# A recommender tower: gathers of one field for 128 samples, five fields of a tile by lookup, a ring of 32 row slots

## The diff under test

- A gather takes one field of the 128 samples of a tile. Before, it took 128 consecutive (sample, field) pairs, so that a copy out of PSUM had to be cut at the samples' borders into up to three copies.
- Three fields are looked up in the first tile and five in each later one: 78 in all, and 434 gathers. The five tables come in ten half-table loads through two buffers, and each half is split into three bf16 parts after one of the first ten units of gathered rows.
- The row slots are a ring of 8 units of 4 slots, with no border between tiles. A unit is gathered when the one 8 before has been turned.
- The PSUM ring has two buffers. All 512 product matmuls of a tile run in one stretch (`dots`) after its last unit, into a PSUM tensor of their own, and VectorE transposes them from there; the copies through `blocks` are gone.
- The ids for the lookups come by DMA, broadcast to 125 partitions as integers in SBUF, and VectorE's comparisons read them there. Before, TensorE turned them into PSUM. There is one one-hot buffer instead of two.
- The tiles are unrolled; there is no loop. The products of a tile are put in order and stored with its own small DMA.

```diff
-HOT = 2
-HOTS = (2, 1)
-HOTS_FIRST = (0, 2)
-HOTS_LAST = (2, 0)
+HOT = 5
+HG = 3
 PARTS = 3
-RING = 3
+RING = 2
+ROW_UNITS = 8
+HIDDEN = 512
...
+def hots(t):
+    return 3 if t == 0 else HOT
+def schedule(t):
+    order = "c0 c1 c2 c3 c4 c5 c6 h0 c7 d" if t == 0 else "c0 h0 c1 f c2 1 c3 h1 c4 2 c5 3 c6 d"
+    return [(x[0], int(x[1:] or 0)) for x in order.split()]
+def units(t, kind, n_fields):
+    h = hots(t)
+    if kind == "h":
+        return [range(a, min(a + HG, h)) for a in range(0, h, HG)]
+    return [range(a, min(a + FG, n_fields)) for a in range(h, n_fields, FG)]
 def slot_order(table_rows):
-    by_size = sorted(range(len(table_rows)), key=lambda f: (table_rows[f], -f))
+    by_size = sorted(range(len(table_rows)), key=lambda f: (table_rows[f], f))
     hot = sorted(by_size[:HOT])
     return hot + [f for f in range(len(table_rows)) if f not in hot]
...
+        rows = [sb(f"rows{r}", [P, FG, D]) for r in range(ROW_UNITS)]
...
+        parts = sb("parts", [VP, PARTS, HOT, VC, D], BF16)
+        hot_ids = [sb(f"hot_ids{u}", [VP, HOT, P], I32) for u in range(2)]
+        one_hot = sb("one_hot", [VP, VC, HOT, P], BF16)
...
+        ring_ps = [psum(f"ring_ps{k}", [P, DC, FG, P]) for k in range(RING)]
+        dots_ps = psum("dots_ps", [P, SQ, N])
...
+        def split_after(t, kind, k):
+            if kind != "c":
+                return []
+            n = cold_no[t, k]
+            return [n] if n < LOADS else []
...
+            def load_hot_ids(t):
+                sp.dma_start(hot_ids[t % 2][:].rearrange("p h s -> p (h s)"),
+                             ids_hot[t:t + 1, :].to_broadcast([VP, HOT * P])).then_inc(hot_ids_landed[t % 2], 16)
+            def load_table(j):
+                if j > 1:
+                    sp.wait_ge(parts_made_dve, 2 * (j - 1))
+                sp.dma_start(loaded[j % 2][:], table_of(j)).then_inc(table_landed[j % 2], 16)
+            sp.dma_start(ids_all[:, 0:1, :], ids_cold[:, 0:1, :]).then_inc(ids_landed[0], 16)
+            sp.dma_start(starts_sb[:], starts).then_inc(ids_landed[0], 16)
+            sp.dma_start(ids_all[:, 1:, :], ids_cold[:, 1:, :]).then_inc(ids_landed[1], 16)
+            for j in range(2):
+                load_table(j)
+            for t in range(2):
+                load_hot_ids(t)
+            for j in range(2, 6):
+                load_table(j)
...
+            for n, (t, k) in enumerate(cold):
+                if k == 0 and t < 2:
+                    pool.wait_ge(rows_known, t + 1)
+                if n >= ROW_UNITS:
+                    before = cold[n - ROW_UNITS]
+                    pool.wait_ge(ring_ready, DC * (use_no[before[0], "c", before[1]] + 1))
+                for a, f in enumerate(units(t, "c", N)[k]):
+                    pool.indirect_dma_start(
+                        rows[n % ROW_UNITS][:, a, :], None, table,
+                        bass.IndirectOffsetOnAxis(ap=rows_all[:, t, f:f + 1], axis=0),
+                    ).then_inc(rows_landed[n % ROW_UNITS], 16)
...
+            def ring_free(use, c):
+                if use >= RING:
+                    pe.wait_ge(ring_moved[c], use + 1 - RING)
+            def turn(t, k):
+                use, n = use_no[t, "c", k], cold_no[t, k]
+                pe.wait_ge(rows_landed[n % ROW_UNITS], landed_count(n))
                 for c in range(DC):
+                    ring_free(use, c)
+                    for a in range(len(units(t, "c", N)[k])):
+                        last = pe.transpose(ring_ps[use % RING][:, c, a, :], rows[n % ROW_UNITS][:, a, c * P:(c + 1) * P], ident[:])
+                    last.then_inc(ring_ready, 1)
...
+            def look_up(t, k):
+                use = use_no[t, "h", k]
+                pe.wait_ge(one_hot_made, made_by(t, k))
+                if t < 2:
+                    pe.wait_ge(parts_made_dve, 4 * (units(t, "h", N)[k][-1] + 1))
+                for c in range(DC):
+                    ring_free(use, c)
+                    for a, h in enumerate(units(t, "h", N)[k]):
+                        for v in range(VC):
+                            for x in range(PARTS):
+                                last = pe.matmul(ring_ps[use % RING][:, c, a, :], parts[:, x, h, v, c * P:(c + 1) * P],
+                                                 one_hot[:, v, h, :], start=(v == 0 and x == 0),
+                                                 stop=(v == VC - 1 and x == PARTS - 1))
+                    last.then_inc(ring_ready, 1)
+            def dots(t):
+                for moved in ring_moved:
+                    pe.wait_ge(moved, uses_before(t + 1))
+                if t:
+                    pe.wait_ge(squared, 2 * t)
+                for g in range(SQ):
                     for c in range(DC):
                         for q in range(Q):
+                            x = turned[:, c, g * Q + q, :]
+                            last = pe.matmul(dots_ps[q * SQ:(q + 1) * SQ, g, :], x, x, start=(c == 0), stop=(c == DC - 1))
+                last.then_inc(dots_ready, 1)
...
+        def move_turned(eng, copy, c, t, kind, k):
+            use, slots = use_no[t, kind, k], units(t, kind, N)[k]
+            eng.wait_ge(ring_ready, DC * use + (1 + c))
+            copy(turned[:, c, :, slots[0]:slots[-1] + 1],
+                 ring_ps[use % RING][:, c, 0:len(slots), :].rearrange("p f s -> p s f")).then_inc(ring_moved[c], 1)
...
+            def make_one_hot(t, k):
+                h = units(t, "h", N)[k]
+                dve.wait_ge(hot_ids_landed[t % 2], 16 * (t // 2 + 1))
+                for v in range(VC):
+                    last = dve.tensor_scalar(one_hot[:, v, h[0]:h[-1] + 1, :], hot_ids[t % 2][:, h[0]:h[-1] + 1, :],
+                                             row_no[:, v:v + 1], None, ALU.is_equal)
+                last.then_inc(one_hot_made, 1)
+            def split(j):
+                dve.wait_ge(parts_made_act, 2 * j + 1)
+                dve.tensor_tensor(loaded[j % 2][:], loaded[j % 2][:], part(0, j), ALU.subtract).then_inc(parts_made_dve, 1)
+                dve.wait_ge(parts_made_act, 2 * j + 2)
+                dve.tensor_tensor(part(2, j), loaded[j % 2][:], part(1, j), ALU.subtract).then_inc(parts_made_dve, 1)
+            def square(t):
+                dve.wait_ge(dots_ready, t + 1)
+                if t:
+                    dve.wait_ge(pairs_picked[0], t)
+                    dve.wait_ge(pairs_picked[1], t)
+                for rows_j in (slice(0, HALF), slice(HALF, N)):
+                    dve.transpose(squares[:, rows_j.start * N:rows_j.stop * N].rearrange("p (j i) -> p j i", i=N),
+                                  dots_ps[:, :, rows_j].rearrange("p s j -> p j s")).then_inc(squared, 1)
+                if t:
+                    dve.wait_ge(feat_ready, t)
+                else:
+                    dve.wait_ge(dense_landed, 16)
+                dve.tensor_copy(picked[:, F1 - ND:], dense_sb[:, t, :]).then_inc(dense_put, 1)
+                dve.wait_ge(squared, 2 * t + 2)
+                pick(dve.tensor_copy, 1).then_inc(pairs_picked[1], 1)
...
+            make_one_hot(0, 0)
+            for t in range(TILES):
+                if t == 1:
+                    make_one_hot(1, 1)
+                for kind, k in schedule(t):
+                    if kind in "ch":
+                        move_turned(dve, dve.tensor_copy, 0, t, kind, k)
+                        for j in split_after(t, kind, k):
+                            split(j)
+                    if kind == "h" and t + 1 < TILES and not (t == 0 and k):
+                        dve.wait_ge(ring_ready, DC * use_no[t, "h", k] + DC)
+                        make_one_hot(t + 1, k)
+                    if kind == "3":
+                        move_y(t - 1)
+                    if kind == "d":
+                        square(t)
```

More of the change, by code:

```diff
@@ L73, in pick_order @@
             order.append(row(j, j + k) if j + k < n else row(j + k - n, j + 1))
[L74 to L93, removed]
@@ L96, in hots_of @@
-def hots_of(tile, n_tiles):
-    return hots(tile < 2, tile >= n_tiles - 2, tile % 2)
-def lay_out_ids(ids, fields):
[L104 to L118, removed]
-    begin = np.concatenate([[0], np.cumsum(table_rows)])
[L120 to L124, removed]
+    order += [n * (n - 1) // 2 + d for d in range(n_dense)]
@@ new lines, in pick_order, with first_rows @@
+    rows = np.array(order).reshape(-1, P).T
+    columns = np.arange(HIDDEN).reshape(P, -1).T.reshape(-1)
+    return rows[:, :, None], columns[None, None, :]
+def lay_out_ids(ids, fields):
+    of_tile = ids[:, fields].reshape(-1, P, len(fields))
+    gathered = of_tile.transpose(1, 0, 2).reshape(-1, P)
+    looked_up = of_tile[:, :, :HOT].transpose(0, 2, 1).reshape(-1, P)
+    return np.ascontiguousarray(np.concatenate([gathered, looked_up]), dtype=np.int32)
+def first_rows(_, table_rows, fields):
+    begin = np.concatenate([[0], np.cumsum(table_rows)])
+    return np.tile(begin[fields], (P, 1)).astype(np.int32)
```

(191 more changed lines are left out.)

287 lines of the change are left out of this document (83 added, 204 removed).

## The computation

```python
e = jnp.stack([tbl_0[ids[:, 0]], ..., tbl_31[ids[:, 31]]], axis=1)   # (2048, 32, 256)
iu, ju = jnp.triu_indices(32, k=1)
z = jnp.einsum('bnd,bmd->bnm', e, e)[:, iu, ju]                     # (2048, 496)
h = jnp.concatenate([z, dense_ctx], axis=1)                         # (2048, 512)
h = jnp.maximum(h @ W_top1 + b_top1, 0.0)                           # 512 -> 512
h = jnp.maximum(h @ W_top2 + b_top2, 0.0)                           # 512 -> 256
y = h @ W_top3                                                      # 256 -> 1
```

## The kernel as it stood

| | before |
|---|---|
| median of 3 runs | 643.84 us |
| profiled execution, its own time / span | 647.01 / 644.9 us |
| TensorE busy (matmul) | 459.4 us, 71% |
| TensorE granted clock, mean | 0.847 of full |
| GpSimd busy | 471.8 us, 73% |
| VectorE / ScalarE busy | 221.3 / 155.8 us |
| software DMA queue, share of the 16 engines | 34.9% |
| chain that ended last, largest shares | GpSimd 64%, issue 23%, TensorE 10% |

### Profiler output for the unedited kernel

One profiled execution on the slowest core, in us unless ns is written; L12 is line 12 of the kernel. 1 busy time (PEld: TensorE's weight loads), 2 busy tenths in 40 slices (PEclk: granted clock), 3 DMA queues, 4 the chain that ended last, 5 costly groups with the idle time before them and its releaser, 6 DMA issues.

```text
span 644.9 us, 25081 instructions
## 1 busy us (share of the span) xinstructions
PE 459.4 (71%) x11152; PEld 420.6 (65%) x11152; DVE 221.3 (34%) x617; ACT 155.8 (24%) x534; POOL 471.8 (73%) x497
## 2 busy tenths in 40 slices
PE   1448679587497866978579686878759785884666
PEld 0348669476497856967478575877649674874656
DVE  1255143332424323243423514244242433422212
ACT  1242213122122320323104221132212231221211
POOL 6787777777777777777777777777777777777750
PEclk9958969888887876979779888889778898887887
DMA  4663333333333333333333333343333333333330
GB/s 116 195 186 103 106 108 110 108 109 107 107 109 106 107 108 110 108 109 107 105 109 106 108 108 109 110 107 107 106 107 108 109 110 107 109 106 107 107 90 2
DMA packets 28893, 70.20 MB, mean 109 GB/s; under 512 B 11579, under 2 KB 12347, under 8 KB 28539
## 3 DMA queue, kind: packets, MB, share of 16 engines
q0 software_dynamic: 23520, 64.26, 34.9%
q1 hardware_dynamic: 5270, 4.31, 2.2%
HBM read 68.52 MB, written 0.01 MB: 106 GB/s over the span
## 4 chain that ended last, share of the span: by engine, by line
POOL 64%; issue 23%; PE 10%; DMA 2%; DVE 0%; POOLq 0%; ACT 0%; SPq 0%; DVEq 0%
POOL rows L338 64%; PE ring_ps L358 3%; PE ring_ps L405 2%; PE ring_ps L385 2%; DMA rows<-in_table,rows_now 2%; PE ring_ps L482 1%; PE feat_ps L439 1%; PE ring_ps L490 0%; DMA starts_sb<-in_starts 0%; PE feat_ps L429 0%; POOLq L152 0%; DVE squares L634 0%; POOLq L268 0%; PE ring_ps L474 0%; ACT blocks L555 0%
## 5 line engine op out<-in xcount | busy, mean ns | idle before, releaser
L338 POOL DMA_INDIRECT rows<-in_table,rows_now x490 | 471.0, 961 | 151.8 <-issue 146.9
L385 PE MATMUL ring_ps<-ident,rows 128*128 128x128 f32 x980 | 152.4, 308 | 137.8 <-DMA rows<-in_table,rows_now 137.1
L385 PEld LDWEIGHTS ring_ps<-ident,rows 128*128 128x128 f32 x980 | 125.9, 159 | 149.5 <-issue 128.8
L405 PE MATMUL ring_ps<-turned 128*32 128x32 f32 x8192 | 133.1, 220 | 19.9 <-issue 18.2
L405 PEld LDWEIGHTS ring_ps<-turned 128*32 128x32 f32 x8192 | 118.9, 130 | 37.7 <-issue 31.1
L547 DVE COPY turned<-ring_ps 128x18 f32<-128x18 f32 (+10 forms) x196 | 32.9, 168 | 199.1 <-PE ring_ps L385 198.3
L543 DVE COPY turned<-ring_ps 128x480 f32<-128x480 f32 (+6 forms) x128 | 81.1, 634 | 38.3 <-PE ring_ps L385 38.3
L358 PE MATMUL ring_ps<-one_hot,hot_part 125*128 125x128 bf16 x1056 | 74.4, 242 | 22.5 <-issue 22.4
L358 PEld LDWEIGHTS ring_ps<-one_hot,hot_part 125*128 125x128 bf16 x1056 | 71.9, 111 | 23.7 <-issue 23.4
L543 ACT COPY turned<-ring_ps 128x480 f32<-128x480 f32 (+6 forms) x128 | 71.4, 558 | 48.5 <-PE ring_ps L385 48.5
L547 ACT COPY turned<-ring_ps 128x18 f32<-128x18 f32 (+10 forms) x196 | 35.7, 182 | 139.4 <-PE ring_ps L385 138.4
(11 more groups left out here) (37 smaller groups left out, 127.2 us busy)
## 6 DMA issues: line engine op xcount, KB each, us to landing
rows<-in_table,rows_now POOLq DMA_INDIRECT x490, 2.7
hot_rest<-in_table SPq DMA_DIRECT2D x2, 1000.0 KB
w_sb<-in_W_top SPq DMA_DIRECT2D x1, 1024.0 KB, 6.4
w_sb<-in_W_top SPq DMA_DIRECT2D x1, 512.0 KB, 7.0
picked<-in_dense_ctx SPq DMA_DIRECT2D x16, 8.0 KB, 1.9
ids_all<-in_ids SPq DMA_DIRECT2D x1, 238.0 KB, 2.6
starts_sb<-in_starts SPq DMA_DIRECT2D x1, 224.0 KB, 2.7
ids_all<-in_ids SPq DMA_DIRECT2D x1, 34.0 KB, 1.9
```

The lines of the kernel that those rows point to most:

```text
L338: pool.indirect_dma_start(rows[u][:, k, :], None, table, bass.IndirectOffsetOnAxis(ap=rows_now[:, u, k:k + 1], axis=0),).then_inc(rows_lan ...
L385: turned_row = pe.transpose(bank[c][:, (k + hot) % FG, :], rows[u][:, k, c * P:(c + 1) * P], ident[:])
L405: last = pe.matmul(products(use, g // FG)[q * SQ:(q + 1) * SQ, g % FG, :], x, x, start=(c == 0), stop=(c == DC - 1))
```

## A guess before measuring

GpSimd was taken to bound the kernel before, TensorE after, at some 36.2 us a tile. First tile's products to 64 us, fifteen tiles adding 543 and a 14 us tail gave 621 us, range 596 to 654 us.

## On the chip

The changed kernel takes 745.74 us, the median of four runs (741.87 to 747.81), against 644.42 us before: 1.156 times as long (95% interval 1.153 to 1.158). 621 us was forecast.

What follows compares the result with a forecast made beforehand.

Steps and rivals of the forecast that it cites:

- GpSimd bounds the kernel, and 56 gathers less take 70 us off it: Gathers, before the change: 490 make 613 of 645 us; 434 remain, 1.25 us each, 33.8 us a later tile.
- TensorE needs 34 to 35 us a tile: Later tiles on TensorE: lookups, transposes, products and layers sum to 35 us, or 34 with overlaps counted once.
- 1 us covers pauses in issue: Later tiles on TensorE: 1 us a tile added for issue pauses, beside 1.2 us for the last PSUM copy.
- TensorE hardly idles, so the clock should stay near full: TensorE's clock in the changed kernel: expected near full because the engine, at some 36.2 us a tile, hardly idles.
- The first tile is paced by 29 gathers: First tile: 29 gathers set its pace, with sixteen half-size subtractions there.
- which the subtractions delay by about 12 us: Gathers: twenty half-size VectorE subtractions, sixteen in the first tile, were expected to cause about 12 us of delay.
- its products end near 64 us: First tile: its product matmuls were expected to end near 64 us, before fifteen tiles of 36.2 us.
- The tail: Kernel's end after the last products: 14 us, the same as before the change.
- The low end of the range: Whole kernel: 596 us, said to be GpSimd alone setting the pace.
- The strongest way to end slower: VectorE's SBUF comparisons delay gathers, starved TensorE drops to half clock: 39 us a tile, 663 us; slower by over 1%: 0.18.

## Afterwards

### Why the prediction was wrong

**The main cause.** The change takes 745.7 us instead of 644.4 because it moves the limit from GpSimd to TensorE, with five fields looked up in a tile, and at the same time puts all 512 small product matmuls of a tile in one run. That run takes TensorE 14.3 us for 8 us of matmuls: after every 128 of them it stands still for 1.1 to 3.2 us, 98 us in the kernel. A tile then costs TensorE 42.6 us, while before the kernel as a whole needed 40.2 us a tile (644 / 16). Both halves are needed. With the same products in the same long run and two lookups a tile, most pauses stayed (84 us) and the kernel took 640.1 us, 1% less than before. With five lookups and the products spread between lookup matmuls, the pauses fell by 41 us, TensorE's busy time fell by 31 with a higher clock, other waits grew, and the kernel took 702.9 us, 43 less than the change. No run removed all the pauses. Taking their 98 us off 745.7 by subtraction leaves 647, about the time before: they account for the loss, and the gain of 23 us that was forecast would still be missing.

**What the pauses are.** They lie a multiple of 256 instructions apart in TensorE's stream (128 matmuls with their weight loads), move on by 27 or 28 products from tile to tile in the unrolled kernel, and fell on the same product in each round of the loop before. With lookup matmuls placed between the products they still came after every 128 or 256 matmuls, both kinds counted together. The queue for instructions moved packets of 16.4 KB; with half of the products left out it moved 32 packets less for 8192 instructions less, 256 a packet, and the kernel lost 125 us, where the matmuls left out are worth 66. So I take the pauses for TensorE's wait for its next block of instructions. That reading rests on where they fall, on the size of a packet and on how they shrink when slower matmuls stand between the products. No row names a wait for instructions, and the arrival of a block was not seen directly.

**GpSimd bounds the kernel, and 56 gathers less take 70 us off it.** Right for GpSimd: the time in its gathers went from 471.0 to 423.5 us. It was worth nothing, since GpSimd then waited 136.2 us for TensorE to free row slots. That TensorE would set the pace was forecast too, but at 36.2 us a tile.

**TensorE needs 34 to 35 us a tile; 1 us covers pauses in issue.** This term failed. The lengths of the matmuls were about right: the 42.6 us of a tile less 98.3 / 16 = 6.1 us of pauses are 36.4, against the 35.2 that the sum had without pauses. But the 1 us is near what the kernel before showed (18.2 us in front of its products, 1.1 a tile), where a tile's products came in runs of 128, 128 and 256 with slower work between them. It was sized as a constant of the kernel, while the measured pauses changed with the order of the same matmuls. The sum had 15 us of pauses and 98.3 were there: 83 of the 125 us by which the forecast missed.

**TensorE hardly idles, so the clock should stay near full.** Wrong for the same reason. In a pause of 2.7 us the granted clock fell from 2.4 to 1.2 GHz and the work behind the products began at 1.2 GHz; the mean was 0.865. With the products spread it was 0.975, and the same matmuls were busy for 547 us instead of 578.

**The first tile is paced by 29 gathers, which the subtractions delay by about 12 us; its products end near 64 us.** That put their start at 55.6 us; they began at 73.4, 18 us later. The gathers did not pace the tile: they were delayed by 3 us in all and the last ended at 42.6 us. The forecast did not count that the ids for the lookups land at 19 us behind two half tables, nor that a half table waits behind the weights until 65 us. With the loads in another order the products began at 65.4 us and the kernel took 740.3 us; the 10 us that are left to 55.6 have no run of their own. From the first tile's products to the second's went another 50.7 us, 8 more than a later tile. These 18 and 8, the 83 of the pauses, and some 14 tiles x 1.2 us in which the matmuls were slower than summed make up the 125 or so.

Two smaller terms do not fit their sources. The tail was put at 14 us "as now", while 628.19 + 1.94 to the end of the span at 644.9 is 14.8 (13.6 after the change). The low end of the range, said to be GpSimd alone, is 596 us, while the sum's own terms give 64 + 15 x 33.8 + 14 = 585.

**The strongest way to end slower is that the comparisons hold up gathers.** Slower was right in the end, but not by this way. Timeline after, VectorE and GpSimd, while eight comparisons read SBUF:

```profile
320.51 2.73 DVE L466 TENSOR_SCALAR one_hot<-hot_ids,row_no 125x384 bf16<-125x384 int32 x8 [3.46 <-PE ring_ps L348]
...
321.63 1.10 POOL L316 DMA_INDIRECT rows<-in_table,rows_all  x1 [4.23 <-PE ring_ps L334]
```

The gather beside them takes 1.10 us instead of 0.95, and the next one 1.03. The Trainium skill, "SBUF — State Buffer", section "Who interferes with whom", says that of a VectorE instruction in a two-port mode, which a `tensor_scalar` can enter, and a GpSimd instruction, the one issued first blocks the other for the whole of its time. This trace shows a delay of 0.15 us or less beside instructions of 0.34 us each, so they cost little here; no row tells in which mode they ran.

### What to carry to other kernels

In this kernel small matmuls that followed one another at 16 ns left TensorE standing after every 128, most likely for want of instructions. Where a profile shows such pauses, mix the small matmuls with longer ones instead of collecting them, above all once TensorE sets the pace. When work moves to an engine that had slack, ask of its pauses in issue what made them short before, and carry them to the new order of the work rather than as a constant. A change that relieves the limiting engine by loading another is worth at most the distance to that other engine, counted at the clock and with the pauses that it will really have: here 33.8 us a tile on one stood against 42.6 on the other.

### What the runs showed of the hardware

- In a run of product matmuls (16 ns each, with their weight loads) TensorE stopped every 256 instructions. From the second tile on, the parts of a run began 3.5 to 4.6 us apart; the pauses were 1.1 to 3.2 us. In the changed kernel no such pause stood in a run of lookup matmuls (57 ns each); where lookups stood between products, 8.8 us of pauses fell on lookups.
- The queue for instructions moved 108 packets of 16.4 KB, and 76 with 8192 TensorE instructions less: 256 instructions a packet.
- Pauses of the same size stood in the last tile, when no gather was left to share the DMA engines with: 1.93, 2.19 and 1.54 us.
- VectorE transposed the products straight from PSUM in 695 ns for 512 elements, against 1034 ns from SBUF before.
- Half-size subtractions with both inputs in SBUF (1.2 us) stretched a gather from 0.95 to at most 1.94 us. Full-size ones before (2.29 us) stretched one to 2.24 us.
